# Five dense neighbour sums of a graph network: two float32r products per pair of tiles become one plain float32 product

## The chip, the cores and the metric

The program runs on one core of one Trainium2 chip. The metric is the device time of one execution in microseconds (us). The engines that matter here are TensorE (PE, with its weight loads shown apart as PEld), VectorE (DVE), ScalarE (ACT), GpSimd (POOL, which here mostly starts transfers and gathers) and the DMA queues that SyncE (SP) and POOL start.

## The reference, cut to what matters

Four graph layers run one after the other on 6250 nodes with 256 features and one fixed list of 100000 edges. Five times the program needs, for every node, the sum (or mean) of its neighbours' rows over the same edges:

```
deg = max(segment_sum(ones, dst), 1)
for l in range(3):                                   # L0: three rounds
    agg = segment_sum(h[src], dst) / deg
    h = relu(agg @ W_agg[l] + h @ W_self[l] + b_hid[l])
...                                                  # L1: attention over the edges, batch norm
agg = segment_sum(x[src], dst)                       # L2: two rounds
h = (x + agg / deg) @ W.T + b                        #     then layer norm, scale, silu
...                                                  # L3: relational messages, an LSTM cell, a small MLP
```

Each layer has a normalization ahead of it and a residual behind it.

## The kernel before, in words

The nodes are padded to 6272, which is T = 49 tiles of 128. The program has these stages, in this order.

**Prologue.** DVE packs the edges into records. Indirect gathers and transposes lay them out, and short rows with one entry per "meet" (a chunk of 256 edges that touches a block of 8 source rows; MEETS is 1174) tell where each meet goes. L1766 to L1818 are that row work.

**Build.** The neighbour matrix `adj` is made in DRAM, 8 rows at a time. Per meet, ACT makes `key_sq` (two activations, L1404) and `hot_key` (L1422), DVE makes two `hot_j` (L1914), PE multiplies them (L1164), DVE adds the product to `staged` (L1929), and SP writes `staged` out (L600). In the same loop one tile of the first layer's input per 24 meets is normalized and multiplied. A second PE product per meet (L1174, with POOL's `ends_fold` of L766) adds up the degrees in PSUM. A block whose meets number more than 16 is cut into parts, which are stored as extra rows, so that the matrix has KT = 51 tiles of rows for 49 tiles of nodes.

**Dense passes 0 to 4.** Each is `adj` transposed times a table of node rows. A pass has NG = 7 groups of GT = 7 destination tiles. For a group PE walks over the 51 row tiles, in chunks (`slab`) of two or three that SP loads in a ring of four (L628). For each row tile and each destination tile it multiplies the slab's 128 x 128 piece with the table row tile `X` (L1080). A table row holds two halves of 256 columns: a float32r rounding of the value ("high", ACT L1366 or L1522) and what the rounding left ("low", DVE L1897 or L2154). So one pair of tiles is two matmuls, which add into the same sums:

```
for half in range(2):
    last = nc.tensor.matmul(sums_of(parity, j), slab[...], X[:, d, half * D:(half + 1) * D], ...)
```

The sums take two sets of PSUM banks in turn, by group. At a group's start three matmuls of zeros (L1074) open the banks. While PE works on group g, the rows that follow from group g-1 are finished between its row tiles: DVE scales and adds (`s_x`, L1951), ACT takes the nonlinearity, PE transposes (L941) and multiplies by the weights (L946; L1029 to L1039 in pass 4), and the results go to a table in DRAM (L794). Before a pass begins, the table is loaded whole into `X` (L613), as far as the last group allows, and the cut blocks' rows are gathered into two more tiles (L784).

**Attention stage** between passes 2 and 3: POOL zeroes `acc` (L872), then gathers rows edge by edge; batch norm over all nodes; then seven batches of seven tiles ("ga", L2121 to L2165) make the table of pass 3.

**Last stage**: POOL zeroes `acc` again (L924), gathers messages edge by edge, and each tile runs through the cell and the MLP.

Each engine runs its queue in order. What crosses engines waits on semaphores.

Of the kernel before, what the change touches and what calls it, by code (L numbers as in the profile page):

```python
# [14 lines left out]
P = 128  # L15
# [4 lines left out]
def build(nc, io, out):  # L20
# [41 lines left out]

    PART = 16
    MORE = 32
    assert (C2 - 1) // PART <= MORE
    PARTS = BLOCKS + MORE
    AT_ONCE = 8
    KT = PARTS * DG // P
    assert KT * P == PARTS * DG  # L70

# [5 lines left out]
    SIZES = [3, 2] * 9 + [3, 3]  # L77
    assert sum(SIZES) == KT
# [6 lines left out]
    with ctx:  # L85
# [25 lines left out]
        rdeg_dram = dram("rdeg_dram", (NP,))  # L111
        adj = dram("adj", ((PARTS + AT_ONCE) * DG, NP))
        tables = [dram(f"table{n}", (NP, 2 * D)) for n in range(2)]
# [15 lines left out]
        idx_more = sb("idx_more", [P, 2], I32)  # L129
# [9 lines left out]
        nothing = sb("nothing", [1, 2 * D], F32R)  # L139
# [20 lines left out]

        s_own = sb("s_own", [P, 2, D])
        s_res = sb("s_res", [P, 2, D])
        s_out = sb("s_out", [P, 2, D])
        s_tab = sb("s_tab", [P, 2, 2 * D], F32R)
        s_x = sb("s_x", [P, D])
# [7 lines left out]
        with ExitStack() as scope:  # L174
# [3 lines left out]
            ends_all = sb("ends_all", [P, ROWS3], scope=scope)  # L178
            to_i = sb("to_i", [1, ROWS3], I16, scope=scope)
            iota_j = sb("iota_j", [P, J], BF16, scope=scope)  # L180
            fold = sb("fold", [P, FOLD], scope=scope)
            zeros = sb("zeros", [P, J], scope=scope)
# [3 lines left out]
            with ExitStack() as early:  # L186
# [22 lines left out]
                run_row = sb("run_row", [1, ROWS3], scope=early)  # L209
                to_row = sb("to_row", [1, ROWS3], scope=early)  # L210
                cut_row = sb("cut_row", [1, ROWS3], scope=early)
                keep_row = sb("keep_row", [1, ROWS3], scope=early)
                code_row = sb("code_row", [1, ROWS3], scope=early)
                goes_row = sb("goes_row", [1, ROWS3], scope=early)
                part_i = sb("part_i", [P, 4], I32, scope=early)
                part_f = sb("part_f", [P, 4], scope=early)
                more_f = sb("more_f", [P, 2], scope=early)
# [12 lines left out]
            with ExitStack() as late:  # L230
                ends_fold = sb("ends_fold", [P, 4, FOLD], F32R, scope=late)
                hot_j = sb("hot_j", [P, 4, 2, J], BF16, scope=late)
                hot_key = sb("hot_key", [P, 4, 2, P], BF16, scope=late)
                staged = sb("staged", [P, AT_ONCE, J], F32R, scope=late)
                key_sq = sb("key_sq", [P, 2, 2, P], scope=late)
                deg_q = sb("deg_q", [FOLD, J], scope=late)

        with ExitStack() as scope:
            X = sb("X", [P, KT, 2 * D], F32R, scope=scope)  # L240
            slab = sb("slab", [P, SLABS, max(SIZES), COLS], F32R, scope=scope)

        with ExitStack() as scope:
            ring = sb("ring", [P, U, GW], scope=scope)
            onehot = sb("onehot", [P, 2 * U, P], scope=scope)
            onehot_t = sb("onehot_t", [P, HALF, P], scope=scope)
            idx_slot = sb("idx_slot", [P, 2 * U], I32, scope=scope)
# [4 lines left out]
            bn_a = sb("bn_a", [P, D], scope=scope)  # L253
            bn_b = sb("bn_b", [P, D], scope=scope)
            bn_mean = sb("bn_mean", [P, D], scope=scope)
            acc = sb("acc", [P, T + 1, GW], scope=scope)
            hbuf = sb("hbuf", [P, B, D], scope=scope)
            hT = sb("hT", [P, B * Q, P], scope=scope)
            tbuf = sb("tbuf", [P, B, GW], scope=scope)
            xb = sb("xb", [P, B, D], scope=scope)  # L260
            rb = sb("rb", [P, B, D], scope=scope)
            tab_b = sb("tab_b", [P, B, 2 * D], F32R, scope=scope)
# [18 lines left out]
        BANK_DEG = 4  # L281

        def sums_of(parity, j):

            bank, half = (3 * parity + (j - 1) // 2, (j - 1) % 2) if j > 0 else (6, 0)
            return psum[:, bank, half * D:(half + 1) * D]
# [68 lines left out]
        BEFORE = ["in", "l0", "l1", "ga", "s0"]  # L355
        TABLE_OF = [0, 1, 0, 0, 1]
# [1943 lines left out]
```

## Time and profile before

| what | value |
|---|---|
| median of 3 runs | 8872.86 us (8871.52 to 8882.52) |
| the profiled execution's own time | 8875.77 us |
| its span in the profile | 8873.9 us |
| mean granted TensorE clock | 0.877 of full speed |
| PE busy | 6919.3 us, 78% |
| DVE, ACT, POOL busy | 41%, 30%, 28% |
| bytes that the DMA queues moved | 1593 MB |

### The profile page before, as it was taken

The page shows a single profiled execution, that of the slowest core. Times are in us where ns is not written, and L with a number is a line of the kernel's source. Part 1 is how long each engine was busy: PE and PEld are TensorE (multiplying, and loading weights), DVE is VectorE, ACT ScalarE, POOL GpSimd, SP SyncE. Part 2 cuts the span into 40 slices and gives each one's busy share as a digit, 9 for nine tenths or more (in the row PEclk, how much of TensorE's full clock was granted, in tenths as well). Part 3 has the DMA queues.
Part 4 walks back from the last instruction along what each step waited for, and adds up shares of the span by engine and source line. Part 5 has one row for each costly group of instructions (what it writes and reads, how often), then busy time and mean ns, then how long its engine had stood idle before and what let it go on. Part 6 is the DMA issues. An engine that isn't in the chain of part 4 may idle for free.

```text
span 8873.9 us, 150479 instructions
## 1 busy us (share of the span) xinstructions
PE 6919.3 (78%) x42252; PEld 5732.9 (65%) x42253; DVE 3621.8 (41%) x10691; ACT 2668.8 (30%) x7377; POOL 2496.9 (28%) x3799
## 2 busy tenths in 40 slices
PE   2666666689999999996766676479999996666666
PEld 1222222279999999994555554379989994556555
DVE  4888888810000001113555556512222222444443
ACT  1888888810000001111111111312223332222222
POOL 1111111101111111114666663001111113666664
PEclk9888888889999999996777777789999996888887
DMA  3444444477787787772323333387786662333332
GB/s 88 166 164 164 162 163 164 166 283 264 268 316 261 268 319 261 249 255 85 83 82 84 83 83 88 112 298 281 282 316 224 230 224 77 99 99 99 99 99 76
DMA packets 664646, 1593.47 MB, mean 180 GB/s; under 512 B 87463, under 2 KB 302520, under 8 KB 664185
## 3 DMA queue, kind: packets, MB, share of 16 engines
q1 hardware_dynamic: 534441, 1221.78, 38.7%
q0 software_dynamic: 129872, 366.85, 13.9%
q8 instruction: 258, 4.23, 0.2%
q14 instruction: 75, 0.61, 0.0%
HBM read 1199.09 MB, written 395.63 MB: 180 GB/s over the span
## 4 chain that ended last, share of the span: by engine, by line
PE 32%; issue 7%; another core or an unknown queue 5%; DVE 4%; DVEq 2%; DMA 2%; ACT 2%; POOL 0%; SPq 0%; ACTq 0%; POOLq 0%
PE psum L1080 13%; PE psum L1320 5%; PE psum L1290 3%; PE psum L1224 2%; PE psum L1302 1%; DVEq L2041 1%; PE psum L1039 1%; DVE acc L2038 1%; PE psum L1029 1%; PE psum L1212 1%; PE psum L941 1%; DMA slab<-adj 1%; PE psum L1037 1%; PE psum L1200 1%
## 5 line engine op out<-in xcount | busy, mean ns | idle before, releaser
L1080 PE MATMUL psum<-X,slab 128*128 128x256 f32 x24990 | 3207.6, 288 | 74.6 <-DMA slab<-adj 70.4
L1080 PEld LDWEIGHTS psum<-X,slab 128*128 128x128 f32 x24990 | 3090.9, 194 | 105.3 <-DMA slab<-adj 74.0
L1164 PE MATMUL psum<-hot_j,hot_key 128*128 128x392 bf16 x2348 | 687.3, 380 | 512.8 <-ACT hot_key L1422 431.6
L2038 DVE TENSOR_TENSOR acc<-acc,psum 128x264 f32 (+1 forms) x1660 | 698.9, 421 | 816.0 <-PE psum L1320 296.2
L1404 ACT ACTIVATE key_sq<-iota_row,edge_key 128x128 f32<-128x128 f32 x2348 | 813.7, 394 | 119.6 <-DVE staged L1874 2.3
L1929 DVE SCALAR_TENSOR_TENSOR staged<-staged,keep_all,psum 128x392 fp32r<-128x392 f32 x1174 | 726.9, 619 | 256.6 <-PE psum L1164 224.4
L1164 PEld LDWEIGHTS psum<-hot_j,hot_key 128*128 128x128 bf16 x2348 | 154.6, 102 | 987.1 <-ACT hot_key L1422 786.7
L1951 DVE SCALAR_TENSOR_TENSOR s_x<-psum,rdeg,s_own 128x256 f32<-128x256 f32 x245 | 118.5, 484 | 1361.0 <-DMA s_own<-own_dram 685.8
L794 POOL DMA_DIRECT2D table<-s_tab x147 | 79.7, 542 | 2068.4 <-DVE s_tab L1897 2025.4
L766 POOL TENSOR_TENSOR ends_fold<-fold,ends_all 128x16 fp32r<-128x16 f32 x1174 | 271.6, 231 | 1346.4 <-PE psum L1174 1323.7
L1174 PE MATMUL psum<-staged,ends_fold 128*16 128x392 f32 x1174 | 645.6, 550 | 0.7 <-DVE staged L1929 0.4
L1914 DVE TENSOR_SCALAR hot_j<-iota_j,edge_col 128x392 bf16<-128x392 bf16 x2348 | 642.5, 316 | 3.4
L1361 ACT COPY s_hT<-psum 128x256 f32<-128x256 f32 x392 | 145.4, 371 | 1548.8 <-PE psum L941 1548.3
L1422 ACT ACTIVATE hot_key<-key_sq,ones 128x256 bf16<-128x256 f32 x1174 | 578.9, 493 | 0.0
L946 PE MATMUL psum<-wbuf,s_hT 128*128 128x256 f32 (+1 forms) x2156 | 536.4, 387 | 6.5 <-ACT s_hT L1361 6.5
L864 POOL DMA_INDIRECT ring<-gat_table,idx_slot x420 | 420.7, 1002 | 309.2 <-ACT idx_slot L1476 172.3
L864 POOL DMA_INDIRECT ring<-rel_table,idx_slot x420 | 430.6, 1025 | 247.5 <-ACT idx_slot L1476 125.8
L1212 PE MATMUL psum<-dst_tab,onehot_t 128*128 x1660 | 250.0, 289 | 303.1 <-ACT onehot_t L1481 286.6
L1212 PEld LDWEIGHTS psum<-dst_tab,onehot_t 128*128 128x128 f32 x1660 | 251.1, 229 | 347.5 <-issue 339.5
L946 PEld LDWEIGHTS psum<-wbuf,s_hT 128*128 128x128 f32 x2156 | 413.3, 204 | 66.6 <-ACT s_hT L1361 11.9
L941 PE MATMUL psum<-ident,hbuf 128*128 128x128 f32 x270 | 81.5, 405 | 460.6 <-issue 300.9
L1897 DVE TENSOR_TENSOR s_tab<-psum,s_tab 128x256 fp32r<-128x256 f32 x196 | 82.9, 423 | 819.6 <-ACT s_tab L1366 819.6
(354 smaller groups left out, 8903.3 us busy)
## 6 DMA issues: line engine op xcount, KB each, us to landing
slab<-adj SPq DMA_DIRECT2D x385, 1344.0 KB, 6.3
slab<-adj SPq DMA_DIRECT2D x315, 896.0 KB, 5.8
adj<-staged SPq DMA_DIRECT2D x1174, 196.0 KB, 1.9
X<-table SPq DMA_DIRECT2D x35, 1792.0 KB, 13.3
table<-s_tab POOLq DMA_DIRECT2D x147, 256.0 KB, 2.8
s_own<-own_dram POOLq DMA_DIRECT2D x245, 128.0 KB, 5.1
own_dram<-s_out POOLq DMA_DIRECT2D x147, 128.0 KB, 5.4
table<-s_tab SPq DMA_DIRECT2D x49, 256.0 KB, 2.1
```

The costliest lines, as they stand in the source:

```text
L864: nc.gpsimd.indirect_dma_start(out=to, out_offset=None, in_=tab, in_offset=bass.IndirectOffsetOnAxis(ap=idx_slot[:, r * HALF + u:r * HALF ...
L946: last = nc.tensor.matmul(ps[:, 0:n], s_hT[:, q, :], w(q), start=(q == 0), stop=(q == Q - 1))
L1080: last = nc.tensor.matmul(sums_of(parity, j), slab[:, c % SLABS, u, j * P:(j + 1) * P], X[:, d, half * D:(half + 1) * D], start=(d == 0 an ...
L1164: last = nc.tensor.matmul(psum[:, s % 4, 0:J], hot_key[:, s % 4, h, :], hot_j[:, s % 4, h, :], start=(h == 0), stop=(h == 1))
L1174: nc.tensor.matmul(psum[0:FOLD, BANK_DEG, 0:J], ends_fold[:, s % 4, :], staged[:, s % AT_ONCE, :], start=static and t * BUILD + s == 0, st ...
L1212: last = nc.tensor.matmul(ps_log[:, v, :], onehot_t[:, v, :], dst_tab[:, bass.ds(nc.tensor.snap(tiles[v], min_val=0, max_val=T - 1), 1), : ...
L1320: nc.tensor.matmul(psum[:, u % GB, 0:D], onehot[:, u, :], homes[r][:, v, 0:D], start=True, stop=True).then_inc(sem("mm"), 1)
L1404: last = nc.scalar.activation(key_sq[:, s % 2, h, :], iota_row[:], ACT.Square, bias=edge_key[:, h, bass.ds(t * BUILD + s, 1)], scale=-1.0)
L1422: nc.scalar.activation(hot_key[:, s % 4, :, :], key_sq[:, s % 2, :, :], ACT.Relu, bias=ones[:, 0:1], scale=-2.0).then_inc(sem("hot_key"), 1)
L1914: V.tensor_scalar(hot_j[:, s % 4, h, :], iota_j[:], edge_col[:, h, bass.ds(n, 1)], None, op0=ALU.is_equal).then_inc(sem("hot_j"), 1)
L1929: V.scalar_tensor_tensor(out=staged[:, s % AT_ONCE, :], in0=staged[:, (s - 1) % AT_ONCE, :].bitcast(F32), scalar=keep_all[:, bass.ds(n, 1) ...
L2038: V.tensor_tensor(a, a, psum[:, bank, 0:w], ALU.add).then_inc(sem("summed"), 1)
```

## The change

1. The tables are plain float32 and stay in SBUF. Passes 0, 2 and 4 read `X0`, passes 1 and 3 read `acc`; ACT writes each finished tile straight from PSUM into the table of the next pass. The high and low halves, the two DRAM tables, their stores and loads, and DVE's "low" subtraction go.
2. One plain float32 matmul per pair of tiles stands in place of two float32r matmuls.
3. Blocks are not cut: 49 row tiles in place of 51, no extra rows, no gather of them, no fill of them with zeros, and less row work in the prologue.
4. The degrees come from a 257th column of ones in `X0`, in pass 0; the degree product per meet goes, and with it POOL's `ends_fold` and the trip of the reciprocals through DRAM.
5. The sums have one set of seven banks. A tile's mean is taken as soon as its own sum is complete, into `g_x`, and the first row tile of the next group waits bank by bank for that. In pass 0 the mean waits for the whole group, since the degrees are made first.
6. What is added to the means (`own`) is loaded once for a group, in place of once for a tile.
7. `acc` is zeroed earlier (at the starts of passes 2 and 4), and the first four slabs of pass 3 are loaded ahead of the batches of "ga".

```diff
-    KT = PARTS * DG // P
-    SIZES = [3, 2] * 9 + [3, 3]
-    assert sum(SIZES) == KT
+    SIZES = [3, 2] * 9 + [2, 2]
+    assert sum(SIZES) == T
...
-            X = sb("X", [P, KT, 2 * D], F32R, scope=scope)
-            slab = sb("slab", [P, SLABS, max(SIZES), COLS], F32R, scope=scope)
+            acc = sb("acc", [P, T + 1, GW], scope=scope)
+            X0 = sb("X0", [P, T, D + 1], scope=scope)
+            slab = sb("slab", [P, SLABS, max(SIZES), COLS], scope=scope)
...
+        def sums_of(j, width=D):
+            return psum[:, j, 0:width]
+        def x_rows(p, d):
+            return acc[:, d, 0:D] if p % 2 else X0[:, d, 0:D]
...
-                        if d == 0:
-                            for b in range(GT // 2):
-                                nc.tensor.matmul(psum[:, 3 * parity + b, :], nothing[:, 0:P], nothing[:], start=True, stop=False)
-                        for j in [*range(1, GT), 0]:
-                            if d == 0 and j == 0 and ph:
-                                pe.wait_ge(*ev(ph + "_pre", GT * (NG - 1) + 2 if i is None else i * (2 * GT) + (GT * (k0 - 1) + 2)))
-                            for half in range(2):
-                                last = nc.tensor.matmul(sums_of(parity, j), slab[:, c % SLABS, u, j * P:(j + 1) * P],
-                                                        X[:, d, half * D:(half + 1) * D],
+                        rows = X0[:, d, 0:width] if p == 0 else x_rows(p, d)
+                        for j in range(GT):
+                            if d == 0 and ph:
+                                pe.wait_ge(*ev(ph + "_pre", tile(j)[0] + 2))
+                            last = nc.tensor.matmul(sums_of(j, width), slab[:, c % SLABS, u, j * P:(j + 1) * P], rows,
+                                                    start=(d == 0), stop=(d == T - 1))
+                            if d == T - 1 and j < GT - 1:
+                                last.then_inc(sem("sums"), 1)
...
-                    if not static or n >= 2:
-                        degrees(t, s - 2)
...
-            def high(ph, ps, stored, parity, place):
-                act.wait_ge(*ev(f"{ph}_tab{parity}", place * 16 + 16))
-                nc.scalar.copy(s_tab[:, parity, 0:D], ps).then_inc(sem(ph + "_hi"), 1)
+            def next_rows(ph, p, ps, t):
+                nc.scalar.copy(x_tile(p, t), ps).then_inc(sem(ph + "_next"), 1)
...
-            def low(ph, ps, parity, t):
-                dve.wait_ge(*ev(ph + "_hi", t + 2))
-                V.tensor_tensor(s_tab[:, parity, D:2 * D], ps, s_tab[:, parity, 0:D].bitcast(F32), ALU.subtract).then_inc(sem(ph + "_lo"), 1)
...
+            def means_and_own(p, tile, k0, i):
+                ph = AFTER[p]
+                first = tile(0)[0]
+                dve.wait_ge(*ev(ph + "_own_in", in_group(0, k0, i, 16, 16)))
+                if p == 0:
+                    at = rdeg[:, bass.ds(first, GT)]
                     dve.wait_ge(*ev("slab_done", in_group(p, k0, i, NC, NC)))
+                    then(V.tensor_scalar(at, psum[:, 0:GT, D:D + 1].rearrange("p j o -> p (j o)"), 1.0, None, op0=ALU.max), "degree", in_group(0, k0, i, 2, 1))
+                    V.memset(carrier[:, 6:7], 0.0)
+                    then(V.reciprocal(at, at), "degree", in_group(0, k0, i, 2, 2))
+                for j in range(GT):
+                    t = tile(j)[0]
+                    if j < GT - 1:
+                        dve.wait_ge(*ev("sums", in_group(p, k0, i, GT - 1, j + 1)))
+                    else:
+                        dve.wait_ge(*ev("slab_done", in_group(p, k0, i, NC, NC)))
+                    V.scalar_tensor_tensor(out=g_x[:, j, :], in0=sums_of(j), scalar=rdeg[:, bass.ds(t, 1)],
+                                           in1=g_own[:, j, :], op0=ALU.mult, op1=ALU.add).then_inc(sem(ph + "_pre"), 1)
...
+            for c in range(SLABS):
+                slab_in(3, 0, c)
             batches(sp, ga_own)
             batches(sp, ga)
...
-            for a, r in enumerate((keep_row, run_row)):
...
-            for a, r in enumerate((code_row, block_row)):
...
-            pe.wait_ge(*ev("more_rows", 1))
+            for b in range(3):
+                last = nc.tensor.matmul(psum[:, b, 0:J], ones[0:1, :], same_row[:, b * J:(b + 1) * J], start=True, stop=True)
```

What the change moves on PE, inside one group of a pass in its loop (pass 1): before, the zero matmuls, then four matmuls for every two pairs; `s_h` and `s_hT` belong to a tile of the group before.

```order
L1074 MATMUL psum<-nothing 128x512 x3
L1080 MATMUL psum<-X,slab 128x256 x28
L941 MATMUL psum<-ident,s_h 128x128 x2
L1080 MATMUL psum<-X,slab 128x256 x28
L946 MATMUL psum<-wbuf,s_hT 128x256 x4
L1080 MATMUL psum<-X,slab 128x256 x42
```

Now, at the same place:

```order
L964 MATMUL psum<-acc,slab 128x256 x14
L835 MATMUL psum<-ident,s_h 128x128 x2
L964 MATMUL psum<-acc,slab 128x256 x14
L840 MATMUL psum<-wbuf,s_hT 128x256 x4
L964 MATMUL psum<-acc,slab 128x256 x21
```

The steps of the tile between stand after as many row tiles as before; half as many matmuls stand between them, now on plain float32, and the zero matmuls are gone.

On DVE, from the last meets of the build to the first tiles of pass 0, before (in brackets what the row waits for):

```order
L1929 SCALAR_TENSOR_TENSOR staged<-staged,keep_all,psum 128x392 [waits stream5,staged,meet_mm]
L1939 TENSOR_SCALAR deg_q<-psum 16x392 [waits degrees]
L1940 RECIPROCAL deg_q<-deg_q 16x392 [waits dve_once]
L1949 ISA [waits slab_done]
L1951 ISA [waits tile_h]
L1951 SCALAR_TENSOR_TENSOR s_x<-psum,rdeg,s_own 128x256
L1897 TENSOR_TENSOR s_tab<-psum,s_tab 128x256 [waits tile_hi]
L1902 TENSOR_TENSOR s_out<-psum,pbuf 128x256 [waits tile_own_out0,tile_P2]
```

Now:

```order
L1744 SCALAR_TENSOR_TENSOR staged<-staged,keep_all,psum 128x392 [waits stream5,staged,meet_mm]
L1764 ISA [waits slab_done]
L1764 TENSOR_SCALAR rdeg<-psum 128x7
L1765 MEMSET carrier 128x1 [waits degree]
L1766 RECIPROCAL rdeg<-rdeg 128x7
L1774 SCALAR_TENSOR_TENSOR g_x<-psum,rdeg,g_own 128x256 [waits sums]
L1717 ISA [waits tile_next,tile_P2]
L1718 TENSOR_TENSOR s_out<-psum,pbuf 128x256 [waits tile_own_out0]
```

The degrees moved from the end of the build into each group of pass 0, the seven means of a group stand together ahead of its tiles, and the "low" subtraction is gone.

On SP, from the attention stage to the start of pass 3, before:

```order
L682 DMA tbuf<-gat_table 128x7x264
L683 DMA rb<-res 128x7x256
L669 DMA tbuf<-gat_table 128x7x264
L673 DMA res<-xb 128x7x256
L675 DMA rb<-res 128x7x256
L677 DMA table<-tab_b 128x7x512
L679 DMA own_dram<-tbuf 128x7x256
L613 DMA X<-table 128x7x512
L628 DMA slab<-adj 128x3x896
```

Now:

```order
L611 DMA tbuf<-gat_table 128x7x264
L612 DMA rb<-res 128x7x256
L584 DMA slab<-adj 128x3x896
L584 DMA slab<-adj 128x2x896
L600 DMA tbuf<-gat_table 128x7x264
L604 DMA res<-xb 128x7x256
L606 DMA rb<-res 128x7x256
L608 DMA own_dram<-tbuf 128x7x256
```

The slabs (four in all) moved ahead of the batches, and the table's store and load are gone.

## Rows read from the trace of the kernel before

**Rows 1.** The page's first part: busy us, share of the span, instructions.

```profile
PE 6919.3 (78%) x42252; PEld 5732.9 (65%) x42253; DVE 3621.8 (41%) x10691; ACT 2668.8 (30%) x7377; POOL 2496.9 (28%) x3799
```

**Rows 2.** Windows: stretch, length, busy us (count) of PE, PEld, DVE, ACT, POOL; clock, DMA share, GB/s.

```profile
203.80:1801.30 1597.50, 1087.41 (x4305) 448.95 (x4306) 1331.88 (x4012) 1348.55 (x3768) 273.73 (x1177) 0.85 0.45 163
...
1825.00:1934.00 109.00, 95.90 (x718) 94.02 (x718) 0.00 (x0) 0.00 (x0) 0.00 (x0) 0.91 0.89 333
1934.00:2034.30 100.30, 100.30 (x789) 98.28 (x788) 8.68 (x21) 7.67 (x21) 11.28 (x21) 1.00 0.76 270
2545.10:2659.60 114.50, 102.98 (x789) 100.75 (x788) 8.68 (x21) 8.06 (x21) 15.37 (x26) 0.94 0.80 280
3272.10:3387.70 115.60, 102.23 (x789) 99.98 (x788) 12.06 (x29) 8.06 (x21) 18.22 (x31) 0.94 0.80 283
...
5813.80:5923.60 109.80, 96.40 (x717) 94.51 (x717) 0.00 (x0) 0.00 (x0) 0.00 (x0) 0.90 0.89 330
6507.40:6619.50 112.10, 96.50 (x760) 95.02 (x759) 21.88 (x77) 26.87 (x42) 19.49 (x33) 0.92 0.82 295
```

**Rows 3.** Groups of PE by form: busy us, mean ns; idle before, releasers.

```profile
L1080 PE MATMUL psum<-X,slab 128*128 128x256 f32 x24990 | 3207.6, 288 | 74.6 <-DMA slab<-adj 70.4 <-issue 4.1
...
L946 PE MATMUL psum<-wbuf,s_hT 128*128 128x256 f32 x1960 | 517.0, 401 | 6.5 <-ACT s_hT L1361 6.5
```

**Rows 4.** One line's matmuls in group 1 of pass 0: duration ns min/median/max.

```profile
L946 PE MATMUL psum<-wbuf,s_hT x56: 377/379/381, 1941.9 to 2025.6; 128*128 128x256 f32 x56
```

**Rows 5.** Timeline inside group 1 of pass 0 (start us, length us).

```profile
1952.02 0.38 PE L941 MATMUL psum<-ident,s_h 128*128 128x128 f32 x2
...
1952.20 0.48 DVE L1951 SCALAR_TENSOR_TENSOR s_x<-psum,rdeg,s_own 128x256 f32<-128x256 f32 x1 [7.14 <-DMA s_own<-own_dram]
...
1955.58 1.89 PE L946 MATMUL psum<-wbuf,s_hT 128*128 128x256 f32 x8
...
1957.12 8.75 PE L1080 MATMUL psum<-X,slab 128*128 128x256 f32 x70
```

**Rows 6.** Timeline of the last tile after pass 4: a wait between two of its products.

```profile
7465.34 0.69 PE L1037 MATMUL psum<-pbuf,ones 1*128 1x256 f32 x2 [1.23 <-ACT s_u L1588]
```

**Rows 7.** Timeline of the prologue.

```profile
85.78 2.59 DVE L1773 TENSOR_TENSOR_SCAN run_row<-same_row,all_ones 1x1174 f32<-1x1174 f32 x1
...
99.84 0.76 DVE L1784 TENSOR_SCALAR run_row<-goes_row 1x1174 f32<-1x1174 f32 x1
...
132.64 1.14 ACT L1378 COPY keep_all<-psum 128x1176 f32<-128x1176 f32 x1 [4.37 <-PE psum L1140]
...
160.56 2.94 PE L1108 MATMUL psum<-bound_row,ones 1*128 1x391 f32 x4 [13.01 <-DVE bound_row L1823]
```

**Rows 8.** Waits of ACT in the build: us in total, times, longest.

```profile
ACT s_tab L1366 <- PE psum L946: 24.6, 49, 0.5
ACT s_hT L1361 <- PE psum L941: 22.7, 49, 0.6
```

**Rows 9.** Timeline from the end of the build to pass 0.

```profile
1814.02 0.56 SPq L628 DMA_DIRECT2D slab<-adj  x1
...
1825.02 1.61 PE L1074 MATMUL psum<-nothing 1*128 1x512 f32 x3 [23.38 <-DMA slab<-adj]
```

**Rows 10.** A group of DVE in the same stretch.

```profile
L2154 DVE TENSOR_TENSOR tab_b<-psum,tab_b 128x256 fp32r<-128x256 f32 x49 | 20.2, 412 | 47.7 <-ACT tab_b L1522 47.6
```

**Rows 11.** Waits of DVE in the batches of "ga" (5600 to 5800).

```profile
DVE rb L2138 <- DMA rb<-res: 25.0, 5, 5.3
```

**Rows 12.** Timeline at the start of pass 3.

```profile
5813.78 1.64 PE L1074 MATMUL psum<-nothing 1*128 1x512 f32 x3 [27.14 <-DMA slab<-adj]
```

**Rows 13.** Timeline at the starts of the two stages that gather by edges.

```profile
4109.98 11.13 POOL L872 MEMSET acc<- 128x13200 f32 x1
...
7477.89 11.16 POOL L924 MEMSET acc<- 128x13200 f32 x1
...
7481.44 0.48 ACT L1476 CAST idx_slot<-idx_rel 128x5 int32<-128x5 int16 x4 [10.52 <-DVE pbuf L2211]
```

More of the change, by code:

```diff
@@ L252, in build @@
             den = sb("den", [P, B, HEADS], scope=scope)
[L253 to L262, printed above, removed]
+        with ExitStack() as scope:
+            sb("tables_place", [P, (T + 1) * GW + T * (D + 1)], scope=scope)
+            ring = sb("ring", [P, U, GW], scope=scope)
         HOMES = 4
@@ L731, in _ @@
                 pool.reg_mov(r, 0)
-            def by_groups(group):
-                for k in range(NG):
-                    group(tiles_of(k))
             exact = dict(allow_small_or_imprecise_dtypes=True)
@@ L759, in _ @@
                     in_offset=bass.IndirectOffsetOnAxis(ap=chunk_i1[:, s:s + 1], axis=0)).then_inc(sem("edge_rows"), 16)
-            def build(t, steps):
-                for s in range(steps):
-                    if not isinstance(t, int) or t * BUILD + s >= 4:
-                        pool.wait_ge(*ev("degrees", t * BUILD + (s - 3)))
-                    nc.gpsimd.tensor_tensor(ends_fold[:, s % 4, :], fold[:], ends_all[:, bass.ds(t * BUILD + s, 1)].broadcast_to([P, FOLD]),
-                                            ALU.mult).then_inc(sem("ends_fold"), 1)
@@ L788, in rows_after @@
-            def rows_after(ph, table):
-                def group(tile):
+            def rows_after(ph):
+                for k in range(NG):
+                    if k + 1 < NG:
+                        own_in(ph, k + 1)
                     for j in range(GT):
-                        t, place, parity = tile(j)
-                        pool.wait_ge(*ev(ph + "_lo", t + 2))
-                        nc.gpsimd.dma_start(tile_rows(table, t), s_tab[:, parity:parity + 1, :].bitcast(F32)).then_inc(sem(f"{ph}_tab{parity}"), 16)
+                        t, place, parity = tiles_of(k)(j)
@@ L879, in _ @@
             params(nc.gpsimd.dma_start, "s0")
[L880 removed]
             pool.wait_ge(*ev("ga_own_out", 16 + 16 * K))
[L882 to L885 removed]
+            own_in("s0", 0)
+            rows_after("s0")
+            nc.gpsimd.memset(acc[:], 0.0).then_inc(sem("acc_zero"), 1)
             params(nc.gpsimd.dma_start, "s1")
```

440 lines of the change are left out of this document (134 added, 306 removed), and 8 rows, old and new, of the table TILE_EVENTS.

## The prediction

> **What bounds the kernel now.** I read the page first, then windows cut at the stages, then the groups of PE by form, then the timeline inside one group of a dense pass. The page has PE at 78% and no other engine near it [rows 1], but that is a mean over unlike stages. In the build, ACT and DVE are busy some 84% of the time and PE 68% [rows 2]: there ACT's queue sets the pace, and PE has room. Inside a dense group the reader is to see the opposite: PE is busy for 100.30 of 100.30 us at clock 1.00, and ACT and DVE for under 9 us each [rows 2]. There are 35 such groups, of 100 us and more each. Time in them is PE's, matmul by matmul; where a group takes longer, as at 1825, 2545, 3272, 5813 and 6507, PE waited for transfers.
>
> **What one matmul costs.** The change trades two float32r matmuls for one plain one, so two prices decide. For float32r, group 1 of pass 0 gives it: 100.3 us hold 714 of them (51 x 7 pairs, two each), 56 records of products, 14 transposes and 3 zero matmuls [rows 2]. The products are plain float32 of the very shape that the new sums have, 128 x 128 by 128 x 256. The count tells how the trace records them: 20 such matmuls for each of 49 tiles, 980, stand as 1960 records [rows 3], so one plain matmul is two records, while float32r has 24990 records for 51 x 49 x 2 x 5 = 24990 matmuls, one each. One record is 0.38 us long [rows 4] and a run of 8 takes 1.89 [rows 5], which makes (1.89 - 0.38)/7 = 0.2157 us from one to the next, so 0.4314 for one plain matmul. The run's own weight loads are in that. Then the float32r matmuls have 100.3 - 56 x 0.2157 - about 1.5 for the transposes - about 0.9 for the zero matmuls = 85.8 us, 0.120 each; the run of 70 in 8.75 us bears that out [rows 5]. A pair of tiles thus costs 0.240 before and 0.431 after. Fewer instructions is not less work here.
>
> A rule of the Trainium skill speaks for a lower price. TensorE: Matmul & The Clock Gate, section Back-to-back issue gap, holds that in a sustained stream of weight load and matmul the spacing falls below columns over clock, to some 131 ns at 512 columns. If a record of plain float32 streams its 256 columns twice, the page would make a pair some 0.26. The rows do not show such a gain: the plain runs stand at 0.2157, the float32r ones at 0.120 for 256 columns, and the latter runs are 70 long. I take the rows.
>
> **The sum, dense passes.** Per group 49 x 7 = 343 matmuls x 0.4314 = 148.0 us in place of 85.8 + 0.9, so +61.3; the products and transposes between stay. Over 35 groups: **+2145**.
>
> Waits that go: the tables are in SBUF, so the first groups and those with a reload no longer wait for them. Group 0 of pass 0 took 109.0 and of pass 3 109.8 where 86.7 is work: -22.3, -23.1. The first groups of passes 1 and 2 took 114.5 and 115.6 against 100.3: -14.2, -15.3. That of pass 4 took 112.1 against some 94.3 (85.8 + 0.9 + 7 x 4 records + transposes), and I take 15.5 of it [rows 2]. Together **-90**. Slabs don't take their place: 22.5 MB a group over 163 us is 138 GB/s, where 270 flowed at 0.76 busy [rows 2].
>
> Waits that come: with one set of banks, PE may not begin the next group before DVE has taken the means. In passes 1 to 4 the seven means (0.48 each [rows 5]) start as each sum completes, while PE still has up to six matmuls (2.6 us) of the last row tile, and they are taken one by one as PE reaches the banks: nothing. In pass 0 they all wait for the group's end and for two short operations; PE starts some 1.6 us late and then follows means of some 0.6 against its 0.43, so 2.7 x 7 = **+19**. In pass 4 the last tile's three steps all fall on row tile 48 (they had 48, 49 and 50); PE then waits 1.23 us between two of them [rows 6], some 0.5 between the others, and if its clock falls for it, about 3 in all, x 6 = **+18**. The 257th column: 2401 matmuls x four passes of one column = **+4**. Dense passes in all: 2145 - 90 + 41 = **+2096**.
>
> **The sum, the rest.**
> - Prologue: PE's row product at 160.56 waits for DVE. Without the second row, the codes and the cut blocks' search it follows `keep_all`, which ends at 133.78: -26.8. That in turn moves forward by the row work that goes: from 85.78 to 100.6 whole (11 operations, 14.8), and by five more of some 1.3: -21.3 [rows 7]. **-48**, at least 26.8, perhaps 65 if the zero fill's traffic delayed the transfers between.
> - Build: ACT sets the pace, so the degree product, hidden behind it, is worth little. ACT waits 22.7 + 24.6 us for PE in it [rows 8], of which shorter PE queues give back a part. But a less busy PE may be granted 1.2 GHz more often than now (0.85 mean [rows 2]), which doubles just these waits. Ends -47 and +47; I take **-15**.
> - From build to pass 0: the degrees' trip and `X` ahead of the first slab go. The first slab now can be issued some 3 us after the last store and needs 11 from issue to use, as from 1814.02 to 1825.02 [rows 9], at most: **-14** (between -9 and -16).
> - "ga": DVE's 49 subtractions go, some 0.33 each where it doesn't wait, -16 [rows 10]; the waits of `rb` for its load, 25.0 [rows 11], go with the 1.8 MB store that ran ahead of it. Against that the four slabs, 4.6 MB, delay one load of `tbuf`, some 8. **-33** (between +10 and -41).
> - Start of pass 3: 27.14 us idle [rows 12], of which 1.6 stay: **-25.5**.
> - `acc` zeroed earlier: 11.13 us ahead of the first gather; the second time ACT's indices are ready only at 7481.9, so 7 of 11.16 [rows 13]: **-18**.
>
> -48 - 15 - 14 - 33 - 25.5 - 18 = -153.5. The span becomes 8873.9 + 2096 - 153.5 = 10816; with the 1.9 us around it 10818. The profiled run stands 2.9 above the median of the three, so **10815**, 1.22 times the time before.
>
> **The rivals.**
> 1. *The stream tightens* (the other side): in long runs a record of plain float32 follows the last as soon as a float32r one does, 0.120, so a pair costs 0.240 as before. Then 12005 x 0.191 = 2293 come off: 8522, 4% faster. It decides below 0.269 a pair. For it speaks only that the plain runs here are short, 8 records against 70. Against it, those 8 hold 0.2157 with new weights in each. (The Trainium skill's rule above would take 12005 x 0.17 off, 8780.) If a plain matmul in this place took one record at float32r's pace, 12005 x 0.311 would come off, 7080; the 1960 records of 980 matmuls speak against it.
> 2. *The group edges stall everywhere*: the single set of banks costs PE 3 us and then a spell at half clock (1.7) at all 35 edges, because DVE reaches the means late. +168 - 19 = 10965. It needs DVE to be late; under 9 us busy in 100 [rows 2] speaks against it, the 22 at 6507 less so.
> 3. *The build slows*: PE, less busy, stays at 1.2 GHz and ACT's waits double, with `staged` later too: 15 + 47 to 90 more, 10880 to 10920. That rows 2 show 0.85 with PE at 68% speaks for some of it.
> 4. *More cover goes*: the prologue gains 65 and the build 47, 10766.
>
> **How the numbers follow.** My forecast has 0.70 (10730 to 10890 by its own bounds), rival 1 0.04 with its second form, rival 2 0.08, rival 3 0.10, rival 4 0.08. The range 10700 to 10940 holds the forecast, rivals 3 and 4 and the unknown costs added as squares (the pitch alone, 0.2133 to 0.220, is -58 to +103). What this kernel's measurements can tell from no change is about 0.2%, 18 us. Slower by more: 0.95; faster: 0.04; the same, which no case gives by itself, 0.01.
>
> **What would show it.** The dense line has 24010 records some 0.216 us apart and about 380 ns long. A group of passes 0 and 1 takes 161 to 169 us at clock 1.00, of pass 4 some 187. PE's waits for slabs fall from 70 us to near nothing; waits for `g_x` show in pass 0 alone. The first meet starts near 156 in place of 204, pass 0 some 10 us after the build. Groups near 105 us would make the price of a pair wrong; PE idle at the edges of passes 1 to 4 the means; a build whose 1597 us change by over 50 the cover of PE by ACT.

## The result and the profile after

| what | before | after |
|---|---|---|
| median of 8 runs each | 8873.58 us (8870.74 to 8882.52) | 10801.20 us (10796.58 to 10808.51) |
| ratio of the medians, 95% interval | | 1.2172 (1.2159 to 1.2185) |
| the profiled execution, and its span | 8875.77, 8873.9 us | 10772.5, 10770.7 us |

The change makes the kernel 22% slower. The median lies 14 us under the forecast of 10815 and inside its range. The profiled execution was the shortest that the changed kernel showed, 28.7 us under the median; what shortened it is not known, since the others left no trace; a candidate, the clock in pass 4, stands below. The terms of the prediction are checked against this one trace, whose span is 45 us under the forecast one (10816). So 45 us of error in the terms have to be found, though the median hides two thirds of them.

The page of the changed kernel: its span, the row of PE, and the dense line's two groups of matmuls (count | busy us, mean ns | idle before it and why). They answer [rows 1, 3].

```profile
span 10770.7 us, 141479 instructions
PE 8946.1 (83%) x39975; PEld 7100.3 (66%) x39976; DVE 3491.7 (32%) x10427; ACT 2667.1 (25%) x7376; POOL 2037.1 (19%) x2258
...
L964 PE MATMUL psum<-X,slab 128*128 128x256 f32 (+1 forms) x14406 | 3189.6, 380 | 22.2 <-DMA slab<-adj 12.3
...
L964 PE MATMUL psum<-acc,slab 128*128 128x256 f32 x9604 | 2104.3, 379 | 9.7 <-issue 6.2
```

14406 and 9604 records are 24010, two for each of 12005 pairs, each some 380 ns long. The 24990 float32r records of before were 288 ns long [rows 3]. PE's waits for slabs are down to one, of 12.3 us, at the start of pass 0.

The timeline inside a group of pass 1 (start, length, line, count) gives the distance from one record to the next: (4.70 - 0.38) / 20 = 0.216 us.

```profile
3099.66 4.70 PE L964 MATMUL psum<-acc,slab 128*128 128x256 f32 x21
```

Windows of the changed kernel: the build, the first two groups of pass 0, one group of pass 1, and the passes 0 to 4 whole. They answer [rows 2].

```profile
core 0: us, PE busy (x) PEld busy (x) DVE busy (x) ACT busy (x) POOL busy (x), PEclk, DMA share, GB/s
149.00:1742.00 1593.00, 1020.16 (x3130) 346.99 (x3130) 1315.45 (x3951) 1344.07 (x3763) 2.28 (x3) 0.66 0.43 156
1754.70:1907.00 152.30, 150.97 (x687) 131.57 (x687) 0.95 (x5) 0.00 (x0) 0.00 (x0) 0.99 0.47 160
1907.00:2070.75 163.75, 162.53 (x757) 141.93 (x757) 6.12 (x18) 7.55 (x22) 4.77 (x8) 1.00 0.44 149
1754.70:2893.00 1138.30, 1128.10 (x5223) 984.72 (x5223) 38.01 (x107) 45.39 (x127) 28.62 (x48) 1.00 0.44 150
2893.00:4029.80 1136.80, 1132.46 (x5293) 995.19 (x5294) 43.76 (x103) 53.04 (x148) 35.44 (x59) 1.00 0.45 151
3054.80:3216.40 161.60, 161.60 (x757) 142.12 (x756) 5.95 (x15) 7.54 (x21) 4.78 (x8) 1.00 0.45 151
4029.80:5191.30 1161.50, 1160.69 (x5545) 1016.66 (x5544) 122.45 (x568) 101.70 (x273) 126.53 (x191) 1.00 0.46 155
6902.40:7988.20 1085.80, 1082.62 (x5055) 951.49 (x5056) 114.87 (x426) 165.90 (x253) 32.07 (x53) 1.00 0.46 157
7988.20:9270.80 1282.60, 1272.41 (x6105) 1079.32 (x6103) 177.86 (x785) 285.37 (x590) 104.32 (x151) 1.00 0.43 144
```

The reader is to see a group of pass 1 filled by PE to the last microsecond, 161.6 us long, at clock 1.00 and with the DMA engines at 0.45. PE idles less in the passes than before, and yet a group without waits is 61.3 us longer: 161.6 against 100.3 [rows 2].

The stages, from the first and last records of each, in us:

| stretch | before | after | change | by the prediction |
|---|---|---|---|---|
| start to the first meet | 205.6 | 148.0 | -57.6 | -48 |
| build | 1594.4 | 1593.9 | -0.5 | -15 |
| last meet to pass 0 | 26.6 | 12.9 | -13.7 | -14 |
| passes 0 to 2 | 2205.0 | 3436.6 | +1231.6 | +1258 |
| last rows to the attention stage | 75.4 | 74.2 | -1.2 | 0 |
| attention products | 1370.8 | 1357.6 | -13.2 | -11 |
| "ga" and the start of pass 3 | 337.5 | 279.3 | -58.2 | -58.5 |
| passes 3 and 4 | 1551.3 | 2368.3 | +817.0 | +838 |
| the rest | 1507.3 | 1499.9 | -7.4 | -7 |

### The profile page after: what moved, and what is told of

Its sections match the earlier page's. It is cut to its first block, busy times and chain, and to the rows that moved or that the text cites. A ratio compares the mean times of both kernels' runs of the same rounds, so it can differ in the third digit from the quotient of the medians.

```text
span 10770.7 us, 141479 instructions
## 1 busy us (share of the span) xinstructions
PE 8946.1 (83%) x39975; PEld 7100.3 (66%) x39976; DVE 3491.7 (32%) x10427; ACT 2667.1 (25%) x7376; POOL 2037.1 (19%) x2258
## 4 chain that ended last, share of the span: by engine, by line
PE 34%; issue 5%; DVE 4%; another core or an unknown queue 4%; DVEq 2%; ACT 1%; DMA 1%; POOL 0%; ACTq 0%; SPq 0%
PE psum L964 19%; PE psum L1183 4%; PE psum L1153 2%; PE psum L1085 2%; DVEq L1858 1%; DVE acc L1855 1%; PE psum L1165 1%; PE psum L932 1%; PE psum L922 1%; PE psum L835 1%; PE psum L1073 1%; PE psum L930 1%; PE psum L1061 1%; PE psum L840 0%
## 5 line engine op out<-in xcount | busy, mean ns | idle before, releaser
L964 PE MATMUL psum<-X,slab 128*128 128x256 f32 (+1 forms) x14406 | 3189.6, 380 | 22.2 <-DMA slab<-adj 12.3
L964 PEld LDWEIGHTS psum<-X,slab 128*128 128x128 f32 x14406 | 2710.7, 190 | 399.5 <-DVE g_x L1774 13.4
L964 PE MATMUL psum<-acc,slab 128*128 128x256 f32 x9604 | 2104.3, 379 | 9.7 <-issue 6.2
L964 PEld LDWEIGHTS psum<-acc,slab 128*128 128x128 f32 x9604 | 1817.2, 190 | 255.1 <-issue 8.9
L1038 PE MATMUL psum<-hot_j,hot_key 128*128 128x392 bf16 x2348 | 824.3, 453 | 578.1 <-ACT hot_key L1283 544.5
L1744 DVE SCALAR_TENSOR_TENSOR staged<-staged,keep_all,psum 128x392 f32<-128x392 f32 x1174 | 728.0, 620 | 269.3 <-PE psum L1038 223.2
L1718 DVE TENSOR_TENSOR s_out<-psum,pbuf 128x256 f32<-128x256 f32 x196 | 82.9, 423 | 2233.3 <-ACT X L1229 1222.2
L708 POOL DMA_DIRECT2D own_dram<-s_out x147 | 80.4, 547 | 3025.4 <-DVE s_out L1718 3025.4
L840 PEld LDWEIGHTS psum<-wbuf,s_hT 128*128 128x128 f32 x2156 | 444.5, 212 | 83.3 <-ACT s_hT L1224 11.9
L1153 PEld LDWEIGHTS psum<-hT,wbuf 128*128 128x128 f32 x2064 | 381.4, 232 | 46.8 <-ACT hT L1471 2.6
```

What stands on the lines that cost most here:

```text
L840: last = nc.tensor.matmul(ps[:, 0:n], s_hT[:, q, :], w(q), start=(q == 0), stop=(q == Q - 1))
L964: last = nc.tensor.matmul(sums_of(j, width), slab[:, c % SLABS, u, j * P:(j + 1) * P], rows, start=(d == 0), stop=(d == T - 1))
L1038: last = nc.tensor.matmul(psum[:, s % 4, 0:J], hot_key[:, s % 4, h, :], hot_j[:, s % 4, h, :], start=(h == 0), stop=(h == 1))
L1153: last = nc.tensor.matmul(psum[:, bank, b * P:(b + 1) * P], wbuf[:, q, at:at + P], hT[:, q, :], start=(q == 0), stop=(q == Q - 1))
L1744: V.scalar_tensor_tensor(out=staged[:, s % AT_ONCE, :], in0=staged[:, (s - 1) % AT_ONCE, :], scalar=keep_all[:, bass.ds(n, 1)], in1=psum[: ...
```

## The experiments

The theory is that of the prediction: the loss is the price of the plain float32 matmul, and all else that the change does is a gain. The rivals are that its arrangement (whole blocks, one set of banks, resident tables) holds a part of the loss, and that the order of the dense line sets the distance whatever the type. Each run is compared with runs of the kernel before on its own chip. Where a time stands without a range, the run is a single execution.

**The price alone, put into the kernel before.**

```diff
-for half in range(2):
-    last = nc.tensor.matmul(sums, slab[...], X[:, d, half * D:(half + 1) * D], ...)
+last = nc.tensor.matmul(sums, slab[...].bitcast(F32), X[:, d, 0:D].bitcast(F32), ...)
```

> The kernel before with one edit: in place of the two float32r matmuls of a pair one plain float32 matmul on the high half (the low half is left out of the sums). Everything else of before stays: table loaded from DRAM, 51 row tiles, two sets of banks, the degree product. If the price is the instruction's own, 51 x 49 x 5 = 12495 pairs x (0.431 - 0.240) = +2387 on 8874: 11260, less some 20 to 80 us of waits for slabs and table loads that a longer group covers: 11150 to 11270. A group of pass 0 takes 100.3 + 357 x 0.191 = 168.5 us. If the loss of the change comes from its new arrangement (whole blocks, one set of banks, resident tables), it stays near 8874.

Measured: 11141.25 us, beside 8853.24 for the kernel before. A group of pass 0 in a window of this run:

```profile
1986.80:2155.60 168.80, 168.80 (x788) 147.87 (x787) 8.67 (x21) 7.67 (x22) 11.24 (x21) 1.00 0.48 161
```

168.8 us where 168.5 were expected. The whole came 9 us under the expected range, on a chip whose kernel before was 21 us faster than the 8874 that the range started from. The instruction alone, in the old arrangement, adds 2288 us. The price is its own.

**The price taken out of the changed kernel.**

```diff
-last = nc.tensor.matmul(sums_of(j, width), slab[...], rows, ...)
+for half in range(2):
+    last = nc.tensor.matmul(sums_of(j, width), slab[...].bitcast(F32R), rows.bitcast(F32R), ...)
```

ACT's copies into the tables are written as float32r too.

> The changed kernel with a pair of tiles as two float32r matmuls again, both on the same table row (the rounded value is added twice, the low part is left out, and pass 0 has a 258th column). All else of the change stays. If the price of the plain float32 matmul is the whole loss (0.431 us a pair against 0.240), 12005 x 0.191 = 2293 us come off 10801: 8508, between 8450 and 8560; a group of pass 1 falls from 161.7 to 96.2 us and the records of the dense line stand 0.120 apart. If the whole blocks, the single set of banks or the waits for means carry a part of the loss, the time stays above 8600.

Measured: 8534.54 us, beside 8866.76. A group of pass 1 without waits:

```profile
2645.20:2740.40 95.20, 95.20 (x758) 93.43 (x756) 5.79 (x15) 7.57 (x21) 4.77 (x8) 1.00 0.72 257
```

95.2 us in place of 161.6 makes 66.4 / 343 = 0.194 us a pair between the two ways, where 0.191 was reckoned. The seven tiles per row of the table follow one another as before, so it is not their order that sets the distance. At the old price the new arrangement (here without DVE's low part) is 332 us faster than the kernel before, so on balance it holds no part of the loss.

**One float32r matmul per pair.** The same edit, with one matmul in place of the loop over two.

> The changed kernel with one float32r matmul per pair of tiles (the low part is left out, so the sums are of rounded values; pass 0 has a 258th column). By PE's price alone (0.120 a pair) 12005 x 0.311 = 3734 come off: 7067, a group of pass 1 in 55 us. But a group needs 22.5 MB of slabs, and the fastest that the rows show is 270 GB/s at a DMA share of 0.76, which makes 355 at a full share and 63 us. So I expect the slabs to become the bound: groups of pass 1 of 63 to 75 us with PE waiting for slabs, 7300 to 7700 in all. At 7067 the slabs would have more room than that; above 8000 something else holds the stream.

Measured: 7341.83 us, beside 8866.76. A group of pass 1:

```profile
2311.00:2372.60 61.60, 56.38 (x412) 52.97 (x413) 4.56 (x12) 7.12 (x20) 4.76 (x8) 1.00 1.01 384
```

PE's waits in passes 0 and 1 (us in total, times, longest):

```profile
PE psum L964 <- DMA slab<-adj: 74.9, 63, 12.3
PE psum L964 <- DVE g_x L1774: 39.3, 12, 15.8
```

The DMA engines are full, at 384 GB/s, and PE idles 5 of 61.6 us: the slabs are the bound of such a group at this price, as expected. The groups of pass 1 took 59 to 67 us, where 63 to 75 were expected; some of the wait is for the means.

**Two bfloat16 matmuls per pair.** The counts are small whole numbers, which bfloat16 holds exactly, and they halve the slabs; the two halves of a value take the room of one float32. The edit, shortened:

```diff
-adj = dram("adj", (..., NP))
+adj = dram("adj", (..., NP), BF16)        # staged and slab too
-X0 = sb("X0", [P, T, D + 1], scope=scope)
+X0 = sb("X0", [P, T, 2 * D + 2], BF16, scope=scope)   # acc is read as bfloat16 in the same way
+V.tensor_tensor(x_tile(p, t, 1), ps, x_tile(p, t), ALU.subtract)   # low half, on DVE
+for half in range(2):
+    last = nc.tensor.matmul(sums_of(j, D if half else width), slab[...], halves_of(p, half)[:, d, :] if half else rows, ...)
```

> The changed kernel with tables of two bfloat16 halves in the same room (the value rounded, and what the rounding left, by one more DVE subtraction per tile), bfloat16 neighbour counts in DRAM and slabs, and two bfloat16 matmuls per pair. The sums carry some 16 bits of each value in place of 24. The nearest rows are the build's bfloat16 matmuls of 392 columns, 0.167 to 0.177 apart at clock 1.00, which by columns makes 0.109 to 0.116 for 256, so 0.218 to 0.231 a pair: 12005 x 0.431 less 12005 x 0.225 is -2473: 8328, between 8200 and 8420; groups of pass 1 of 88 to 93 us. Slabs are 11 MB a group, 125 GB/s, no bound. If 256 columns hide less than a weight load and the pair costs 0.240 as with float32r, 8508. If the extra subtraction lies on the path of the build, 20 us more.

Measured: 8272.44 us (8260.77 to 8273.98), beside 8853.24; ratio 0.934 (0.9325 to 0.9356). A group of pass 1 without waits:

```profile
2572.40:2661.50 89.10, 89.10 (x758) 78.33 (x756) 8.12 (x22) 7.49 (x21) 4.77 (x8) 1.00 0.50 148
```

(161.6 - 89.1) / 343 = 0.211 less for a pair, so some 0.22 in place of 0.431. It keeps two parts of every value, some 16 bits in the sums, and beats both kernels; the other faster runs here leave the low part out. The added subtraction shows nowhere in the build (1592.9 us) and as 9 us in "ga" with the start of pass 3 (288.5). Ahead of the first batch, behind its halved slabs, that run took 129.3 us in place of 134.1, so in the batches themselves it costs some 14 us, near the 16 that the prediction took off for it.

**One bfloat16 matmul per pair**, the low half left out, as a test of the slab bound: the same kernel without the loop over halves.

> The kernel with bfloat16 halves (e5_bf16_pair) with the high half alone in the sums: one matmul per pair of tiles; the low half is left out, so the sums are of values rounded to 8 bits. It tests the reading of e2b_one_f32r, whose groups of pass 1 took 61 us with PE waiting for slabs at a DMA share of 1.01 and 384 GB/s. If the slabs held it there, half the bytes free it: a pair at 0.109 makes a group of pass 1 89.1 - 343 x 0.109 = 51.7 us, and 12005 x 0.109 = 1309 come off 8272: 6963, with 10 to 20 us less of that because the group edges weigh more; 6940 to 7060. If something else held the groups at 61 us, they stay there: 7300.

Measured: 7090.34 us, beside 8847.81. The groups of pass 1 inside its loop take 51 to 55 us, so the slabs did hold the run with one float32r matmul at 61. The sum lies 30 us over the range: in passes 2 and 4 (some 65 and 86 us a group) PE now waits for the other engines' work on the rows. The waits of PE in passes 0 to 2 (us in total, times, longest):

```profile
PE psum L968 <- DVE g_x L1782: 43.0, 19, 14.4
PE psum L839 <- ACT s_h L1328: 21.4, 42, 1.8
```

**Means only at a group's end.**

```diff
-if j < GT - 1:
-    dve.wait_ge(*ev("sums", in_group(p, k0, i, GT - 1, j + 1)))
-else:
+if j == 0:
     dve.wait_ge(*ev("slab_done", in_group(p, k0, i, NC, NC)))
```

> The changed kernel, where DVE takes no mean before the whole group is summed, in the passes 1 to 4 as already in pass 0. If the means cost nothing there because they start as each sum completes, they now cost at each of the 27 later edges some 0.6 us until the first mean is done and then 7 x (0.48 - 0.43), about 1 to 2 us: groups of pass 1 of 162.7 to 163.7 in place of 161.5, and 27 to 55 us in all: 10828 to 10856. If the edges stall already as they are (DVE late), nothing changes: 10801. If PE falls to 1.2 GHz after such a wait, 1.7 us more at each edge: up to 10900.

Measured: 10817.24 us (10811.86 to 10829.72), ratio 1.2203 (1.2183 to 1.2224) against 1.2172 of the changed kernel: 0.0031 x 8867 = 27 us, the low end of the expected; the two intervals still overlap by a little, so the sum alone is weak. The five passes in its trace are 33 us longer, 21 of them in the passes 1 to 3; the 12 of pass 4 can't be told from what pass 4 varies by (below). The timeline at an edge of pass 1 (in brackets the idle time before, and what ended it):

```profile
3212.72 1.24 PE L964 MATMUL psum<-acc,slab 128*128 128x256 f32 x5
...
3214.11 2.05 DVE L1770 SCALAR_TENSOR_TENSOR g_x<-psum,rdeg,g_own 128x256 f32<-128x256 f32 x5 [8.07 <-PE psum L964]
...
3214.65 1.56 PE L964 MATMUL psum<-acc,slab 128*128 128x256 f32 x6 [0.69 <-DVE g_x L1770]
```

PE waits for the first mean, then runs behind the others. In the changed kernel the same edge has no idle time (the group of 161.60 above). So the means cost nothing there because they start early, as the prediction had it.

**The earlier starts undone.** The prefetch of four slabs goes, and POOL's two fills of `acc` stand ahead of their gathers again.

```diff
-for c in range(SLABS):
-    slab_in(3, 0, c)
 batches(sp, ga_own)
...
+nc.gpsimd.memset(acc[:], 0.0).then_inc(sem("acc_zero"), 1)
 gathers(GAT)
...
+nc.gpsimd.memset(acc[:], 0.0).then_inc(sem("acc_zero"), 1)
 gathers(FI)
```

> The changed kernel without its three earlier starts: the first four slabs of pass 3 are loaded after the batches of ga, and POOL zeroes acc right ahead of each of the two gather stages. By the terms of the prediction +25.5 for the slabs and +11 and +7 for the zeros: 10801 + 43 = 10844. In the trace the stretch from the last attention product to pass 3 is then 25 us longer than the 279 of the changed kernel, less up to 8 if the four slabs had delayed a load of the first batch; that from the last tile of pass 2 to the last attention product 11 longer than 1358, and that behind pass 4 7 longer than 1500. If other work hides them, each of these stays.

Measured: 10811.93 us (10798.79 to 10825.10), ratio 1.2192 (1.2171 to 1.2212). Against 1.2172 that is +18 us with intervals that overlap, so the whole decides nothing, and 43 was too much. By its trace the attention stretch is 13.5 longer (11 expected), that behind pass 4 3.7 (7 expected), and "ga" with the start of pass 3 only 11.3 (17 to 25 expected). From the end of pass 2 to the first gather it is 88.6 us in place of 77.6, and from the end of pass 4 123.6 in place of 115.8, which bears out the 11 and the 7; behind the second gather the stretch is 4 shorter, for no reason that the runs show. At the start of pass 3, first in this run, then in the changed kernel:

```profile
6918.64 2.72 SPq L584 DMA_DIRECT2D slab<-adj  x4
...
6929.46 0.77 PE L962 MATMUL psum<-acc,slab 128*128 128x256 f32 x1 [16.51 <-DMA slab<-adj]
```

```profile
6902.41 0.92 PE L964 MATMUL psum<-acc,slab 128*128 128x256 f32 x3 [1.02 <-DVE tbuf L1971]
```

Without the prefetch PE idles 16.5 us here; with it, 1.0. Against that, from the last attention product to the first batch it is 129.4 us in this run and 134.1 in the changed kernel: four slabs ahead of the loads cost 4.7. The other 10 of the 27 us that stood here before [rows 12] would be the load of the table, which no run put back.

**The product of the build put back.**

```diff
+nc.tensor.matmul(psum[0:FOLD, 4, 0:J], fold_zero[:], staged[:, s % AT_ONCE, :], ...)   # once per meet
```

> The changed kernel with the second product per meet of the build back on PE (float32r on staged, as before; its weights are zeros and nobody reads its sums, so the output stays the same). It tests why the build did not get shorter when that product went (1594.4 us before, 1593.9 after, where I had 15 less). Theory: the clock. PE without it was granted 0.66 in place of 0.84, its matmuls for the meets took longer, and ACT's waits for DVE's statistics grew (58.5 and 43.4 us, before 47.3 and 34.8) by what its wait for the transposes fell (0.9, before 22.7). Then with the product back the clock returns to some 0.84, the two waits to about 47 and 35, that for the transposes to about 22, and the build stays within 1592 to 1597 us. If the extra waits for the statistics have nothing to do with the product or the clock, they stay at 58 and 43, and the build is 15 to 25 us longer.

Measured: 10773.90 us, beside 8847.81. First ACT's waits for DVE's statistics and PE's transposes in the build of the changed kernel, then the build and those waits in this run:

```profile
ACT sd L1251 <- DVE mv L1701: 58.5, 48, 1.3
ACT s_h L1256 <- DVE nmr L1706: 43.4, 49, 0.9
...
ACT s_hT L1224 <- PE psum L835: 0.9, 4, 0.3
```

```profile
149.00:1742.00 1593.00, 1093.64 (x4281) 449.43 (x4281) 1313.01 (x3931) 1338.37 (x3743) 0.00 (x0) 0.83 0.43 155
...
ACT sd L1262 <- DVE mv L1713: 48.8, 48, 1.2
ACT s_h L1267 <- DVE nmr L1718: 40.1, 49, 1.0
...
ACT s_hT L1235 <- PE psum L836: 23.6, 51, 0.6
```

The clock returns to 0.83 and the wait for the transposes to 23.6. The waits for the statistics fall, but to 48.8 and 40.1, not to 47 and 35. The build took 1601.7 us, 5 more than the range. What the product is worth can't be told: with it the build took 1594.4 us in the kernel before, 1592.8 in the run with the price put in and 1601.7 here; without it 1591.7 to 1595.2 in six of the traces here and 1608.9 in the run with two float32r matmuls.

## Why the prediction was right, point by point

The mechanism held: the price decides, and it was read rightly. That the median came within 14 us of the forecast is in part luck: the misses below have both signs (waits -47, prologue -10, build +14), and the trace in which they stand lies under the median.

**The price** was right. It was read from a neighbour in the same kernel, the products of plain float32 [rows 3 to 5], and it is the same in runs of 21: 0.216 a record. In groups without waits the change is 161.6 - 100.3 = 61.3 us, to the tenth the term. Two runs show it from both sides.

**The tightening stream (rival 1)** did not come: runs of 21 records stand as far apart as runs of 8, and a bfloat16 pair, two records, cost 0.22. The rule that I had weighed for it is that of the Trainium skill, TensorE: Matmul & The Clock Gate, section Back-to-back issue gap, with about 131 ns at 512 columns in a sustained stream. The traces show nothing like it at the 256 columns of the dense line, and none of these runs has a stream of 512.

**The waits that go** were sized too small, and this is the step behind the 45 us. I took 90 off, from the first groups of the passes alone, and put 41 back. The five passes of before, in windows, which I had not read whole:

```profile
1826.60:2545.10 718.50, 699.66 (x5438) 686.06 (x5437) 52.05 (x126) 46.42 (x126) 67.71 (x126) 0.98 0.80 289
2545.10:3272.10 727.00, 709.53 (x5510) 694.45 (x5509) 60.74 (x147) 54.45 (x147) 83.06 (x152) 0.98 0.79 281
3272.10:4031.60 759.50, 737.69 (x5761) 721.95 (x5761) 128.80 (x575) 102.42 (x273) 141.80 (x241) 0.98 0.72 254
5815.40:6507.40 692.00, 667.37 (x5269) 657.20 (x5268) 131.34 (x462) 161.15 (x252) 67.76 (x126) 0.97 0.83 300
6507.40:7366.60 859.20, 841.52 (x6321) 782.84 (x6321) 184.55 (x791) 284.86 (x590) 118.30 (x201) 0.99 0.66 231
```

Window less PE's busy time makes 100.4 us of idle time there and 28.7 after, 72 less, and the clock was 0.97 to 0.99 and is 1.00. The five passes grew by 2048.6 where 61.3 x 35 = 2145 is the price: waits and clock gave back 96 on balance where I had 49. The missing 47 are more than the whole 45; the others cancel. From the first records of the groups one can tell where they lie. The five first groups gave back 86 of the 90. The twenty third to sixth groups took 2145 us before and 3355 after, 1210 more, where their price is 20 x 61.3 = 1226 and I had added some 25 of waits: that is 41 of the 47. I had taken the second group of pass 0 for all that follow a first one. The third and fourth groups of pass 0 before, then of pass 1 after:

```profile
2035.18:2138.49 103.31, 100.40 (x788) 98.31 (x788) 9.16 (x22) 8.03 (x22) 11.28 (x21) 1.00 0.78 271
2138.49:2240.31 101.82, 101.82 (x788) 99.80 (x788) 8.19 (x20) 7.48 (x21) 11.29 (x21) 0.98 0.73 259
```

```profile
3216.45:3380.59 164.14, 161.86 (x757) 141.99 (x756) 6.85 (x16) 7.54 (x21) 5.71 (x9) 1.00 0.45 150
3380.59:3542.39 161.80, 161.79 (x757) 142.29 (x757) 5.25 (x13) 7.54 (x21) 3.82 (x7) 1.00 0.44 150
```

PE's loop turns behind the third and the fifth group. Before, PE idles 2.9 us there, and the next group, though PE fills it, runs at 0.98 and takes 1.5 us more than the 100.3 of the second. After, 2.3 us of idle time are left there, and the next group runs at 1.00.

**The waits that come**: in pass 0 the edge is as said. DVE makes the degrees and PE waits (timeline of the changed kernel):

```profile
1905.77 0.17 DVE L1764 TENSOR_SCALAR rdeg<-psum 128x7 f32 x1 [162.70 <-PE psum L964]
...
1906.41 2.44 DVE L1774 SCALAR_TENSOR_TENSOR g_x<-psum,rdeg,g_own 128x256 f32<-128x256 f32 x6 [0.24 <-DVE rdeg L1766]
...
1906.95 1.78 PE L964 MATMUL psum<-X,slab 128*128 128x257 f32 x7 [1.33 <-DVE g_x L1774]
```

Its first looped group took 163.8 against 161.6 in pass 1: 2.2 us, where 2.7 for the wait and 0.6 for the 257th column were reckoned. In pass 4 I had 3 us a group, 1.7 of waits and the rest for a fall of the clock. The waits came (timeline of the changed kernel), the fall did not:

```profile
8322.12 2.05 PE L922 MATMUL psum<-s_hT,wbuf 128*128 128x128 f32 x16 [0.46 <-ACT s_hT L1224]
8325.41 0.69 PE L930 MATMUL psum<-pbuf,ones 1*128 1x256 f32 x2 [1.24 <-ACT s_u L1448]
```

The groups took 187.8 us at clock 1.00, 2.3 more than the 124.2 of before and the price. In the run with the earlier starts undone, whose pass 4 is the same but for a fill of `acc`, two of the six stand so:

```profile
8173.99:8361.79 187.80, 186.11 (x898) 157.24 (x896) 26.59 (x120) 42.53 (x91) 13.69 (x22) 1.00 0.43 145
8927.18:9118.26 191.08, 189.39 (x897) 159.19 (x896) 26.69 (x120) 42.53 (x92) 13.66 (x22) 0.98 0.43 142
```

So the clock may fall here or not, and the profiled execution of the changed kernel was spared. Pass 4 took 1282.6 us in it, 1290.9 in this run and 1302.0 in the one with the product put back. That may be a part of what made that execution the shortest; the runs don't show it.

**Stalls at every edge (rival 2)** did not come, and the run with late means shows what spares them.

**Prologue**: 10 us too little, ahead of the place where I had looked. From PE's product of `bound_row` to the first meet it is 45 us in both kernels (160.56 to 205.6 and 102.69 to 148.0), the gathers of the edge records included. That this product follows `keep_all` at once came true, and the row work that goes was worth 21.7 us for the 21.3 reckoned. The rest lies ahead of the row work, which starts 9.5 us earlier. The transfers that it waits for, in the kernel before, then in the changed one:

```profile
53.76 0.35 DVE L1750 TENSOR_SCALAR last_tile<-last_rec 1x391 int32<-1x391 int32 x1 [13.82 <-DMA last_rec<-recs]
...
79.30 1.04 DVE L1766 MEMSET same_row<- 1x1176 f32 x1 [14.88 <-DMA block_row<-block_dram]
```

```profile
44.66 0.35 DVE L1601 TENSOR_SCALAR last_tile<-last_rec 1x391 int32<-1x391 int32 x1 [4.09 <-DMA last_rec<-recs]
...
69.82 1.04 DVE L1617 MEMSET same_row<- 1x1176 f32 x1 [14.51 <-DMA block_row<-block_dram]
...
102.69 2.97 PE L990 MATMUL psum<-bound_row,ones 1*128 1x391 f32 x4 [1.23 <-ACT keep_all L1240]
```

The prediction had named the traffic of the zero fill as a reason for a larger gain, up to 65. It fits as the cause, but no run tests it.

**Build**: unchanged where I had -15, within the bounds. The **slower build (rival 3)** came as far as the clock (0.66) and stopped there: what ACT waits longer for DVE (11.2 and 8.6 us) it waits less for PE's transposes (21.8, [rows 8]). Its waits for DVE in the build of the kernel before:

```profile
ACT sd L1390 <- DVE mv L1882: 47.3, 48, 1.3
ACT s_h L1395 <- DVE nmr L1887: 34.8, 49, 0.9
```

**Build to pass 0, "ga", the start of pass 3, the fills** came out at -13.7, -58.2 for -58.5, -13.2 for -11 and -7.4 for -7. In the first of these the four slabs are issued from 1746.04, 3.5 us after SP began to issue the last stores, and PE starts at 1754.68, 8.6 after that where 11 were reckoned. The second fits in its parts too: the wait at the start of pass 3 fell by 26.1 (27.14 [rows 12] to 1.02) where 25.5 was forecast, which leaves 32.1 for "ga" and its 33.

Two slips in the prediction's text change nothing in it: not all 35 groups took 100 us and more (those of pass 3 without waits took 94.3), and rival 2's 3 and 1.7 us at 35 edges make 164.5, not 168.

## What to carry to other kernels

Count the records, not the instructions: a plain float32 matmul is two records, each 1.8 times as far from the next as float32r ones, so one in place of two float32r is a loss of 0.19 us at 256 columns, 2293 us over this kernel's 12005 pairs, and the 332 that the layout around it gained here don't bring that back. Price an operation from a neighbour of the same type and shape in the same trace, and read a stage whole, PE's idle time and clock too, before sizing what its waits are worth. Where the left operand is exact in bfloat16, two bfloat16 halves gave the lowest time of those that kept two parts of each value.

## What was not expected of the hardware

- The build ran as long at a granted clock of 0.66 as at 0.84 (1593.9 and 1594.4 us) in these two traces; the waits of ACT, whose queue sets the pace, only passed from PE to DVE.
- The same waits in the same code can be followed by different clocks. In the run with the earlier starts undone each group of pass 4 after the first has 1.7 us of idle time; three of them stand at 1.00 and 187.8 to 188.0 us, the last two at 0.98 and 191. In the kernel before PE idled 2.85 us ahead of 2342.67, and the 3.3 us behind it show a clock of 0.65; in the changed one it idled 1.84 us ahead of 2565.43, and the 3.5 us behind it show 1.00.
- Slabs flowed at 384 GB/s at a DMA share of 1.01, above the 355 that I had scaled from 270 at 0.76 as the fastest that the rows show. They show 333 at 0.89 too [rows 2], which scales to 374.
